# Moving pieces of ScalarE's and VectorE's hand-written order in an attention and feed-forward kernel

## The chip, the cores and the metric

One core of a Trainium2 chip runs the whole program. The metric is the device time in microseconds, the median of several runs; lower is better. The core has TensorE (PE; PEld are its weight loads), VectorE (DVE), ScalarE (ACT), GpSimd (POOL) and SyncE (SP). Each engine works through its own queue of instructions in order and waits on semaphores for what the others make. TensorE writes to eight banks of PSUM (`bank[0]` to `bank[7]`).

## The reference

Four batches (`B = 4`) of 512 tokens with 512 channels go through an attention layer and a feed-forward layer. Each is fed by a bidirectional recurrence (`cond`), whose gate is the layer's input x. Cut to what matters:

```python
def cond(r, k, v, w, u, time_emb):           # k = v = fside
    tf = sigmoid(sum(time_emb))
    decay = exp(-exp(w)) * (0.5 + 0.5 * tf)
    ek = exp(minimum(k, 30)); ekv = ek * v
    nf, df = forward scan of ekv and ek;  nb, db = the same backward
    euk = exp(minimum(u + k, 30))
    num = nf + nb - ekv + euk * v
    den = df + db - ek + euk
    return sigmoid(r) * num / maximum(den, 1e-8) * (0.8 + 0.2 * tf)

x = x + attention(cond(x, fside, fside, w1, u1, cond_512))    # 16 heads of 32, causal
h = cond(x, fside, fside, w2, u2, cond_512)
gate, up = q_act(h) @ q_w(w_gate).T, q_act(h) @ q_w(w_up).T   # blocks of 32 quantised
x = x + q_act(silu(gate) * up) @ q_w(w_down).T
```

## The kernel before

Channels lie on the partitions: a tile of one batch is `[128, 4, 512]`, `CJ = 4` rows of 128 channels by 512 tokens. After a setup (to about 180 us) in which the feed-forward weights are rounded, the program runs four turns, one for each batch, with everything written out by hand in each engine's queue. `turn(b, more)` exists once for each engine; `more` is false in the last turn. There is no scheduler: the order of the calls is the order of the instructions.

**A turn's attention part.** The 16 heads are four groups `g` of four. TensorE first makes scores by query (`scores(b, g, k)`, L1357, six slots `k` a group, in banks 0 to 3). VectorE takes the row maxima of each slot (`maxima`, L1056) and splits them (`split_maxima`). TensorE transposes them (L1371), ScalarE copies them from bank 2 (`copy_maxima`, L539), and only with this copy does TensorE make the scores again by key (`scores_by_key(b, g, n)`, L1390 to 1393, twelve steps `n`, in banks 4 and 5 in turn). ScalarE makes exponentials of them (`exps(b, g, first, last)`, L546). Step `n` of the keys waits for the exponential `n - 2`. Among the steps of a group stand the score slots of the next one, and a slot waits for the maxima of the slot two before. Then come the products with the values (`weigh_values`, L1408), the reciprocal of the sums on ScalarE (`sum_reciprocal`, L580 and L582) and `normalise` on VectorE (L1076 to 1080). The operands of the scores lie in two `stacks`, filled by DMAs that SyncE and GpSimd issue (L318), each for two of the four heads. `late_high_parts` (ScalarE, L523) and `late_lows` (VectorE, L1069) split the queries and keys of groups 2 and 3; the first waits until all four heads of the other stack have landed, since it overwrites what those DMAs read. `copy_values` (L507) takes the projected values out of PSUM.

**The recurrence** runs beside that, one row `u` of 128 channels after another: `u` 0 to 3 for attention, 4 to 7 modulo 8 for the feed-forward, and `u` 8 to 11 are rows of the next batch. In a row VectorE does `cap` (L920), ScalarE `cap_exp` (L431), VectorE `forward` (a product, L932, and two scans, L933 and L936), ScalarE `weigh` for each scan (L449), VectorE `backward` (two scans, L950) and `add_own` (L959, L961, L964) with ScalarE's `own_exp` (L440); ScalarE makes the reciprocal of `den` in three activations (L464, L471, L479), and VectorE's `finish` (L974 to 984) the quotient. `load_k` (L456) issues the DMA of a later row. A function `live` drops rows that don't exist, so the last turn has no rows 4 to 11 on some of these calls.

**The output projection.** `project_out(b, j, ...)` (L1419) makes the four output rows `j`, four matmuls each, in the order: groups 0 to 2 of row 0, of row 1, group 3 of row 0, groups 0 to 2 of row 2, group 3 of row 1, and so on. Row 0 is thus ready with the 7th matmul, row 1 with the 11th, row 2 with the 15th, row 3 with the 16th. VectorE adds them to x (L1261). ScalarE makes the tanh of each row (L676) behind a table load (L419). VectorE's `join(j)` (L1253, L803, L1256) multiplies it to the recurrence's quotient and collects the block maxima; then `act_scales` and `round_acts` quantise (L833 is the last instruction), and TensorE begins the gate and up products (L1524), having projected the next batch's values and first queries and keys meanwhile (L1323, L1331).

## Time and profile before

| | before |
|---|---|
| median of 3 runs | 902.48 us (902.01 to 903.86) |
| profiled execution, its own time | 902.48 us |
| its span | 900.7 us |
| TensorE busy | 757.4 us, 84% |
| VectorE busy | 772.7 us, 86% |
| ScalarE busy | 468.3 us, 52% |
| GpSimd busy | 73.8 us, 8% |

The span is the time from the first to the last instruction; some 1.8 us lie around it. A row of a timeline has the start, the duration, the engine, the line, the instruction with the tiles that it writes and reads, and in brackets how long the engine was idle before it and whose work ended that. The ends of matmuls are modelled.

### The profile page before, as it was taken

What the parts mean: (1) busy time and instruction counts of PE and PEld (TensorE: products, weight loads), DVE (VectorE), ACT (ScalarE), POOL (GpSimd) and SP (SyncE); (2) the same over time, 40 slices, a digit from 0 to 9 for tenths busy, and PEclk for the clock granted to TensorE, in tenths of its full rate; (3) what the DMA queues carried; (4) which work ended last, traced back from release to release, by engine and by line L of the source; (5) the groups of instructions that cost most, each with busy time, mean ns of one, the idle gap of its engine ahead of it and who ended that gap; (6) DMA issues with size and microseconds to landing.
All of it is one profiled execution on the core that took longest, in us unless ns stands there. A gap on an engine that the chain in (4) does not pass through costs nothing.

```text
span 900.7 us, 10845 instructions
## 1 busy us (share of the span) xinstructions
PE 757.4 (84%) x3985; PEld 388.7 (43%) x3985; DVE 772.7 (86%) x1122; ACT 468.3 (52%) x710; POOL 73.8 (8%) x149
## 2 busy tenths in 40 slices
PE   4667649298789999988899999887999999989696
PEld 1222224145444444455444444554444444654584
DVE  4999999998999879989998799899987897443787
ACT  4965645348566362485763623856645325353340
POOL 1000000111100002111000021110000121100000
PEclk9786778699999999999999999999999999999797
DMA  9623310445400003754000028640000185400001
GB/s 335 247 84 105 105 58 17 88 110 157 109 13 24 1 12 94 199 152 118 13 24 1 12 64 219 162 107 22 24 2 12 29 206 131 102 1 1 1 1 47
DMA packets 30820, 72.27 MB, mean 80 GB/s; under 512 B 5808, under 2 KB 6832, under 8 KB 28976
## 3 DMA queue, kind: packets, MB, share of 16 engines
q1 hardware_dynamic: 19584, 46.67, 17.4%
q0 software_dynamic: 6144, 16.79, 7.9%
q10 hardware_dynamic: 5040, 8.14, 2.8%
q8 instruction: 31, 0.51, 0.2%
q14 instruction: 21, 0.17, 0.1%
HBM read 33.82 MB, written 4.19 MB: 42 GB/s over the span
## 4 chain that ended last, share of the span: by engine, by line
PE 51%; DVE 30%; issue 7%; ACT 6%; DMA 3%; POOL 1%; SPq 1%; ACTq 0%; DVEq 0%
PE bank L1524 9%; PE bank L1331 7%; PE bank L1419 6%; PE bank L1408 5%; PE bank L1536 5%; PE bank L1323 4%; DVE negmax L1056 4%; PE bank L1390 3%; PE bank L1435 3%; DMA stacks<-rows 2%; PE bank L1357 2%; ACT region L546 2%; DVE num L950 2%; PE bank L1392 2%; DVE fn L936 1%
## 5 line engine op out<-in xcount | busy, mean ns | idle before, releaser
L318 POOL DMA_DIRECT2D stacks<-rows x128 | 69.8, 553 | 707.5 <-DVE region L833 346.6
L546 ACT ACTIVATE region<-bank 128x384 f32<-128x384 f32 (+1 forms) x192 | 95.8, 523 | 59.1 <-PE bank L1393 56.5
L1056 DVE TENSOR_REDUCE negmax<-bank 128x4 f32<-128x512 f32 (+2 forms) x96 | 98.6, 1035 | 30.1 <-PE bank L1360 17.3
L1390 PE MATMUL bank<-stacks 128*128 128x512 f32 (+3 forms) x256 | 105.3, 417 | 20.4 <-ACT region L546 20.0
L1331 PE MATMUL bank<-h,wqkv 128*128 128x512 f32 x256 | 115.1, 601 | 4.2 <-DVE region L1284 4.2
L1357 PE MATMUL bank<-stacks 128*128 128x128 f32 (+3 forms) x256 | 77.2, 395 | 13.4 <-DVE negmax L1056 7.8
L1392 PE MATMUL bank<-maxrow,pick 128*128 128x512 bf16 (+3 forms) x256 | 81.4, 318 | 0.0
L1331 PEld LDWEIGHTS bank<-h,wqkv 128*128 128x128 f32 x256 | 48.4, 193 | 61.4 <-issue 55.4
L1390 PEld LDWEIGHTS bank<-stacks 128*128 128x128 f32 x256 | 50.1, 196 | 50.0 <-ACT region L546 40.3
L1323 PE MATMUL bank<-wqkv,h 128*128 128x512 f32 x128 | 60.9, 620 | 4.7 <-DVE h L984 4.7
L1577 PE MATMUL bank<-region,ident 128*128 128x512 f32 x64 | 48.8, 921 | 12.4 <-DVE identb L887 12.4
L1393 PE MATMUL bank<-hide_kq,identb 128*128 128x128 bf16 x256 | 57.1, 223 | 0.0
L1419 PE MATMUL bank<-rows,wo 128*128 128x512 f32 x128 | 56.0, 595 | 0.0
L1357 PEld LDWEIGHTS bank<-stacks 128*128 128x128 f32 x256 | 45.4, 198 | 23.3 <-issue 11.1
L1408 PE MATMUL bank<-region,v_sb 128*32 128x128 f32 (+3 forms) x512 | 49.6, 444 | 4.1 <-ACT region L546 2.7
L1408 PE MATMUL bank<-region,ones 128*32 128x128 f32 (+3 forms) x512 | 48.7, 439 | 0.0
L1284 DVE TENSOR_TENSOR region<-bank,region 128x1024 f32<-128x1024 f32 x24 | 29.3, 1219 | 21.6 <-PE bank L1524 21.6
L1524 PE MATMUL bank<-region,gate_q 128*128 128x512 bf16 x192 | 45.4, 379 | 0.0
L1524 PE MATMUL bank<-region,up_q 128*128 128x512 bf16 x192 | 45.4, 379 | 0.0
L464 ACT ACTIVATE rec<-den 128x512 f32<-128x512 f32 x32 | 20.2, 631 | 46.4 <-DVE den L961 45.8
L1536 PE MATMUL bank<-region,down_q 128*128 128x512 bf16 x192 | 42.4, 379 | 0.0
L693 ACT ACTIVATE region<-bank 128x1024 f32<-128x1024 f32 x24 | 24.6, 1023 | 33.7 <-PE bank L1524 33.7
(178 smaller groups left out, 1484.1 us busy)
## 6 DMA issues: line engine op xcount, KB each, us to landing
stacks<-rows SPq DMA_DIRECT2D x128, 128.0 KB, 4.0
stacks<-rows POOLq DMA_DIRECT2D x128, 128.0 KB, 4.7
kt<-in_fside ACTq DMA_DIRECT2D x30, 256.0 KB, 3.3
region<-in_w_gate SPq DMA_DIRECT2D x4, 1024.0 KB, 11.0
h<-in_x SPq DMA_DIRECT2D x4, 1024.0 KB, 5.7
xt<-in_x SPq DMA_DIRECT2D x4, 1024.0 KB, 7.5
region<-in_w_up SPq DMA_DIRECT2D x4, 1024.0 KB, 5.6
region<-in_w_down SPq DMA_DIRECT2D x4, 1024.0 KB, 4.7
```

The lines of the kernel that those rows point to most:

```text
L318: eng.dma_start(stacks[HD * r:HD * r + HD, at:at + 2, i, :].bitcast(F32), rows[mine, q:k + 1:k - q, :]).then_inc(stacked[s][i], 16)
L546: nc.scalar.activation(probs[:, i, P_AT[tiles[0]]:P_AT[tiles[0]] + columns], bank[4 + n % 2][:, 0:columns], ACT.Exp, scale=SCALE).then_inc ...
L1056: nc.vector.tensor_reduce(o, scored, AX_X, ALU.max, negate=True).then_inc(max_taken, 1)
L1323: mm = nc.tensor.matmul(value_bank(t)[:, :], h[:, j, P * t:P * t + P], wqkv[:, j, 2 * C:3 * C], start=(j == 0), stop=(j == CJ - 1), skip_g ...
L1331: mm = nc.tensor.matmul(qk_banks(g)[s][:, :], wqkv[:, j, C * s + P * g:C * s + P * g + P], h[:, j, :], start=(j == 0), stop=(j == CJ - 1))
L1357: nc.tensor.matmul(o[:, c:c + w], qs[s][:, i, P * t:P * t + P], ks[s][:, i, 0:w], start=(t >= 2 or i % 2 == 0), stop=False, skip_group_che ...
L1390: nc.tensor.matmul(o, ks[s][:, i, P * t:P * t + P], qs[s][:, i, P * t:T], start=True, stop=False, skip_group_check=True)
L1392: nc.tensor.matmul(o, pick[:, i, :], maxrow[:, s, P * t:T], start=False, stop=False, skip_group_check=True)
L1408: mm = nc.tensor.matmul(o[HD * i:HD * i + HD, P * t:T], w, probs[:, i, P_AT[t]:P_AT[t] + CAUSAL[t]], start=(t == 0), stop=(t == TT - 1), t ...
L1419: mm = nc.tensor.matmul(bank[j][:, :], wo[:, g, P * j:P * j + P], attn[g], start=(g == 0), stop=(g == GROUPS - 1), skip_group_check=True)
L1524: mm = nc.tensor.matmul(bank[4 * (f % 2) + o + i][:, :], w[:, j, at:at + P], xq[:, j, :], start=(j == 0), stop=(j == CJ - 1))
L1536: mm = nc.tensor.matmul(bank[j][:, :], down_q[:, 4 * c + f, P * j:P * j + P], inter_q[c][:, f, :], start=(n == 0 and f == 0), stop=(n == F ...
```

## The change

It moves calls in the queues of ScalarE and VectorE; no work is added or taken away, and the queues of TensorE, SyncE and GpSimd stay as they are. In detail:

1. At the start of every turn ScalarE's `copy_maxima(b, 0)` and `copy_values(b, (0,))` go behind `late_high_parts(b)` and the two `weigh(b, 3, ...)`.
2. In turns 0 to 2 the table load after the tanh of h goes ahead of `copy_maxima(b, 1)`.
3. The three activations of `reciprocals(b, 4)`, spread before among exponentials of group 1, stand in one piece, with `own_exp(b, 5)` behind them.
4. So do those of `reciprocals(b, 5)`, and with `own_exp(b, 6)` and `sum_reciprocal(b, 1)` they go ahead of the first exponential of group 2.
5. In turns 0 to 2 VectorE's `add_own(b, 8)`, `forward(b, 9, ...)` and `cap(b, 10)` go from ahead of the four evictions of the output projection to between them, and `join(0)` and `join(1)` stand behind evictions 2 and 3.

```diff
@@ -455,35 +455,19 @@
-            def floored(b, u):
+            def reciprocals(b, u):
...
-            def reciprocals(b, u):
-
-                floored(b, u)
-                logarithm(b, u)
-                inverse(b, u)
@@ -588,11 +572,11 @@
                 copy_raw(b, 2)
-                copy_maxima(b, 0)
                 late_high_parts(b)
-                copy_values(b, (0,))
                 weigh(b, 3, 0)
                 weigh(b, 3, 1)
+                copy_maxima(b, 0)
+                copy_values(b, (0,))
@@ -608,41 +592,30 @@
                     nc.scalar.activation(h[:, :, :], h[:, :, :], ACT.Tanh, scale=0.5).then_inc(tanh_ready, 1)
+                    table(6)
                 copy_maxima(b, 1)
-                if more:
-                    table(6)
                 cap_exp(b, 5)
                 sum_reciprocal(b, 0)
 
                 exps(b, 1, 0, 3)
                 load_k(b, 4)
-                floored(b, 4)
-                exps(b, 1, 3, 4)
-                logarithm(b, 4)
-                exps(b, 1, 4, 5)
-                inverse(b, 4)
-                exps(b, 1, 5, 6)
+                reciprocals(b, 4)
                 own_exp(b, 5)
-                exps(b, 1, 6, 9)
+                exps(b, 1, 3, 9)
...
                 load_k(b, 5)
-                floored(b, 5)
-
-                exps(b, 2, 0, 1)
+                reciprocals(b, 5)
+                own_exp(b, 6)
                 sum_reciprocal(b, 1)
-                exps(b, 2, 1, 2)
-                logarithm(b, 5)
-                inverse(b, 5)
-                exps(b, 2, 2, 3)
-                own_exp(b, 6)
-                exps(b, 2, 3, 4)
+
+                exps(b, 2, 0, 3)
                 weigh(b, 6, 0)
                 weigh(b, 6, 1)
-                exps(b, 2, 4, 9)
+                exps(b, 2, 3, 9)
@@ -1239,10 +1212,6 @@
                 backward(b, 8, 1)
-                add_own(b, 8)
-                forward(b, 9, 0)
-                forward(b, 9, 1)
-                cap(b, 10)
@@ -1259,14 +1228,20 @@
                     nc.vector.tensor_tensor(xt[:, j, :], bank[j][:, :], xt[:, j, :], ALU.add).then_inc(x2_ready, 1)
-                    if not more and j % 2:
-                        join(j - 1)
-                    if j == 1 and not more:
-                        join(1)
-                    if j == CJ - 2 and more:
-                        join(0)
+                    if not more:
+                        if j % 2:
+                            join(j - 1)
+                        if j == 1:
+                            join(1)
+                    elif j == 0:
+                        add_own(b, 8)
+                    elif j == 1:
+                        forward(b, 9, 0)
+                        forward(b, 9, 1)
+                        cap(b, 10)
+                    else:
+                        join(j - 2)
                 if more:
-                    join(1)
                     join(CJ - 2)
                 join(CJ - 1)
```

In the rows below the changed kernel's own line numbers stand; they are smaller by 16 to 27 for the same instruction.

ScalarE's queue at the start of turn 0, before (`maxrow` is the copy of the maxima, `rows` the high parts, `v_sb` the values, `fd` and `fn` the two scans, `region` the exponentials):

```order
L539 ACTIVATE maxrow<-bank 8x512
L523 ACTIVATE rows<-rows 128x2x512 x2
L507 ACTIVATE v_sb<-bank 128x512
L449 ACTIVATE fd<-fd,omd_all 128x511
L449 ACTIVATE fn<-fn,omd_all 128x511
L546 ACTIVATE region<-bank 128x512
L546 ACTIVATE region<-bank 128x384 x2
```

And in the change:

```order
L507 ACTIVATE rows<-rows 128x2x512 x2
L449 ACTIVATE fd<-fd,omd_all 128x511
L449 ACTIVATE fn<-fn,omd_all 128x511
L523 ACTIVATE maxrow<-bank 8x512
L491 ACTIVATE v_sb<-bank 128x512
L530 ACTIVATE region<-bank 128x512
L530 ACTIVATE region<-bank 128x384 x2
```

The copy of the maxima went from the first place to behind two high parts and two scalings.

VectorE's queue beside turn 0's output projection, before (`xt<-bank` is an eviction, `ratio` a join, the last `ek` the `cap`):

```order
L959 SCALAR_TENSOR_TENSOR ekv<-eu,kt 128x512
L961 SCALAR_TENSOR_TENSOR den<-eu,den 128x512
L964 TENSOR_TENSOR num<-num,ekv 128x512
L932 TENSOR_TENSOR ekv<-ek,kt 128x512
L933 SCALAR_TENSOR_TENSOR fd<-decay_all,ek 128x512
L936 SCALAR_TENSOR_TENSOR fn<-decay_all,ekv 128x512
L920 TENSOR_SCALAR ek<-kt 128x512
L1261 TENSOR_TENSOR xt<-bank,xt 128x512 x3
L1253 SCALAR_TENSOR_TENSOR ratio<-region,ratio 128x512
L803 TENSOR_SCALAR region<-ratio 128x512
L1261 TENSOR_TENSOR xt<-bank,xt 128x512
L1253 SCALAR_TENSOR_TENSOR ratio<-region,ratio 128x512
```

And in the change:

```order
L1230 TENSOR_TENSOR xt<-bank,xt 128x512
L932 SCALAR_TENSOR_TENSOR ekv<-eu,kt 128x512
L934 SCALAR_TENSOR_TENSOR den<-eu,den 128x512
L937 TENSOR_TENSOR num<-num,ekv 128x512
L1230 TENSOR_TENSOR xt<-bank,xt 128x512
L905 TENSOR_TENSOR ekv<-ek,kt 128x512
L906 SCALAR_TENSOR_TENSOR fd<-decay_all,ek 128x512
L909 SCALAR_TENSOR_TENSOR fn<-decay_all,ekv 128x512
L893 TENSOR_SCALAR ek<-kt 128x512
L1230 TENSOR_TENSOR xt<-bank,xt 128x512
L1222 SCALAR_TENSOR_TENSOR ratio<-region,ratio 128x512
L776 TENSOR_SCALAR region<-ratio 128x512
```

One eviction now stands ahead of `add_own` and one ahead of `forward`; the first join stands behind the third eviction, as it did.

ScalarE's queue at the start of turn 0's group 2, before (`rec` are the three activations of the reciprocal, `rsum` the two of the sums):

```order
L539 ACTIVATE maxrow<-bank 8x512
L456 DMA kt<-in_fside 128x512
L464 ACTIVATE rec<-den 128x512
L546 ACTIVATE region<-bank 128x512
L580 ACTIVATE rsum<-bank 128x512
L582 ACTIVATE rsum<-rsum 128x512
L546 ACTIVATE region<-bank 128x384
L471 ACTIVATE rec<-rec 128x512
L479 ACTIVATE rec<-rec,half_ln_gain 128x512
```

And in the change:

```order
L523 ACTIVATE maxrow<-bank 8x512
L456 DMA kt<-in_fside 128x512
L465 ACTIVATE rec<-den 128x512
L467 ACTIVATE rec<-rec 128x512
L469 ACTIVATE rec<-rec,half_ln_gain 128x512
L440 ACTIVATE eu<-kt,wu 128x512
L564 ACTIVATE rsum<-bank 128x512
L566 ACTIVATE rsum<-rsum 128x512
L530 ACTIVATE region<-bank 128x512
```

The reciprocal, the exponential of `kt` and the two of the sums stand ahead of the group's first exponential.

## Rows read from the trace of the kernel before

**Rows 1.** Windows of turn 0: length, PE, PEld, DVE, ACT, POOL busy (xinstructions), PEclk, DMA
```profile
181.00:277.00 96.00, 83.17 (x611) 47.05 (x610) 90.69 (x119) 61.79 (x108) 12.74 (x24) 0.98 0.37 94
277.00:306.00 29.00, 29.00 (x68) 12.57 (x68) 26.29 (x50) 13.87 (x22) 0.00 (x0) 1.00 0.02 9
```

**Rows 2.** Timeline, ScalarE, turn 1: start us, us, instruction, [idle before <-releaser]
```profile
378.70 0.59 ACT L539 ACTIVATE maxrow<-bank 8x512 bf16<-8x512 f32 x1 [2.89 <-PE bank L1371]
...
379.20 1.99 ACT L523 ACTIVATE rows<-rows 128x1024 fp32r<-128x1024 f32 x2
...
381.09 0.57 ACT L507 ACTIVATE v_sb<-bank 128x512 f32<-128x512 f32 x1
...
382.79 0.94 ACT L546 ACTIVATE region<-bank 128x512 f32<-128x512 f32 x2
```

**Rows 3.** Timeline, TensorE, the same stretch
```profile
380.02 0.79 PE L1390 MATMUL bank<-stacks 128*128 128x512 f32 x1
...
383.41 0.38 PE L1390 MATMUL bank<-stacks 128*128 128x256 f32 x1 [1.20 <-ACT region L546]
```

**Rows 4.** Line 318 on SyncE's queue, 372.5 to 373.3 us: its one DMA
```profile
L318 SPq DMA_DIRECT2D stacks<-rows x1: 987/987/987, 372.4 to 372.4; - x1
...
DMA to landing us min/median/max: 6.1/6.1/6.1
```

**Rows 5.** Timeline, VectorE, turn 1
```profile
394.42 1.22 DVE L1056 TENSOR_REDUCE negmax<-bank 128x2 f32<-128x1024 f32 x1 [1.77 <-PE bank L1360]
```

**Rows 6.** Timelines, ScalarE and TensorE, turn 1, ahead of group 1's keys
```profile
400.80 0.57 ACT L539 ACTIVATE maxrow<-bank 8x512 bf16<-8x512 f32 x1
...
403.15 0.48 PE L1357 MATMUL bank<-stacks 128*128 128x256 f32 x2
```

**Rows 7.** Timelines, TensorE turn 0; VectorE turns 1 and 3; TensorE turn 3
```profile
233.46 0.50 PE L1357 MATMUL bank<-stacks 128*128 128x512 f32 x1 [1.59 <-DVE negmax L1056]
...
252.68 0.50 PE L1357 MATMUL bank<-stacks 128*128 128x512 f32 x1 [1.40 <-DVE negmax L1056]
...
427.58 0.69 DVE L1076 TENSOR_TENSOR rows<-bank,rsum 128x512 f32<-128x512 f32 x1 [0.45 <-ACT rsum L582]
...
789.21 0.69 DVE L1076 TENSOR_TENSOR rows<-bank,rsum 128x512 f32<-128x512 f32 x1 [2.34 <-ACT rsum L582]
...
792.53 0.45 PE L1357 MATMUL bank<-stacks 128*128 128x384 f32 x1 [0.65 <-DVE negmax L1056]
```

**Rows 8.** Timeline, VectorE, turn 0, beside the output projection
```profile
282.47 0.67 DVE L959 SCALAR_TENSOR_TENSOR ekv<-eu,kt 128x512 f32<-128x512 f32 x1
...
284.44 0.69 DVE L932 TENSOR_TENSOR ekv<-ek,kt 128x512 f32<-128x512 f32 x1
...
287.83 1.28 DVE L1261 TENSOR_TENSOR xt<-bank,xt 128x512 f32<-128x512 f32 x2
...
289.92 0.69 DVE L1261 TENSOR_TENSOR xt<-bank,xt 128x512 f32<-128x512 f32 x1 [0.81 <-PE bank L1419]
...
290.63 0.69 DVE L1253 SCALAR_TENSOR_TENSOR ratio<-region,ratio 128x512 f32<-128x512 f32 x1
```

**Rows 9.** Timeline, ScalarE, the same stretch
```profile
287.42 0.72 ACT L449 ACTIVATE fn<-fn,omd_all 128x511 f32<-128x511 f32 x1
...
288.68 1.28 ACT L419 ACT_TABLE_LOAD   x1
...
289.97 1.67 ACT L676 ACTIVATE region<-xt 128x512 f32<-128x512 f32 x3
```

**Rows 10.** Timelines, TensorE and its weight loads, the same stretch
```profile
276.74 14.00 PE L1419 MATMUL bank<-rows,wo 128*128 128x512 f32 x32
...
305.93 1.60 PEld L1524 LDWEIGHTS bank<-region,gate_q 128*128 128x128 bf16 x8 [0.47 <-DVE region L833]
```

**Rows 11.** Windows of turn 1: length, PE busy (xinstructions), PEclk, DMA share, GB/s
```profile
413.80:417.20 3.40, 1.50 (x9) 1.00 0.82 193
417.20:420.60 3.40, 3.40 (x18) 0.50 0.42 96
```

More of the change, by code:

```diff
@@ L462, in floored @@
                 U = unit(b, u)[2]
+                n = batch_of(b, u)
                 act.wait_ge(summed, U + 1)
                 nc.scalar.activation(rec[:, :], den[:, :], ACT.Relu, bias=-DEN_FLOOR).then_inc(rec_ready, 1)
-            def logarithm(b, u):
-                if not live(b, u):
-                    return
-                act.wait_ge(rec_ready, 3 * unit(b, u)[2] + 1)
+                act.wait_ge(rec_ready, 3 * U + 1)
                 nc.scalar.activation(rec[:, :], rec[:, :], ACT.Ln, bias=DEN_FLOOR).then_inc(rec_ready, 1)
-            def inverse(b, u):
-                if not live(b, u):
-                    return
-                n = batch_of(b, u)
-                act.wait_ge(rec_ready, 3 * unit(b, u)[2] + 2)
+                act.wait_ge(rec_ready, 3 * U + 2)
                 nc.scalar.activation(rec[:, :], rec[:, :], ACT.Exp, scale=-1.0,
                                      bias=half_ln_gain[:, n:n + 1]).then_inc(rec_ready, 1)
-            def reciprocals(b, u):
-                floored(b, u)
-                logarithm(b, u)
-                inverse(b, u)
             for t, d in ((condb, cond), (wu[:, 0, :], w1), (wu[:, 1, :], w2), (wu[:, 2, :], u1), (wu[:, 3, :], u2)):
```

## The prediction

> **What bounds the kernel now.** I first read the busy time by stage [rows 1]. In the attention part of turn 0 VectorE works 90.7 of 96 us and TensorE 83.2. Neither is always busy, so the end is set by a chain that changes engine. From there to the feed-forward part TensorE is busy for all of 29 us. Then I read the timelines where the change moves work, and looked there for three things: what each engine is about to do, what it waits for, and who is queued behind it. Turns 0 to 2 repeat one pattern to within some tenths. Turn 3 has the same start, but only half of VectorE's load.
>
> At a turn's start ScalarE waits 2.89 us for the transposed maxima, copies them (L539, 0.59), and only then does the two high-part copies (L523), the value copy (L507) and the two scalings (L449); its first exponential follows at 382.79 [rows 2]. TensorE starts its scores by key at 380.02 [rows 3], and is stopped at 383.41, for 1.20 us, by that first exponential. Why aren't the high parts done in the 2.89 us of waiting? They need the four heads of the other stack. The last of those DMAs is issued at 372.4 and takes 6.1 us [rows 4], so it lands at 378.5, when the maxima are ready too (378.7).
>
> **Edit 1, `copy_maxima` and `copy_values` behind `late_high_parts` and two `weigh` (4 turns).** ScalarE starts the high parts at 378.6 instead of the maxima at 378.70. The pair takes 381.09 - 379.20 = 1.89 us. From 381.09 to 382.79 there are 1.70 us, of which the value copy holds some 0.5 and the scalings 1.2 [rows 2]. So the maxima are copied from 378.6 + 1.89 + 1.2 = 381.7 to 382.3. TensorE, which waits in order for this copy, starts at 382.4 instead of 380.02: a new wait of 2.4 us. Behind it ScalarE is sooner ready with the exponentials than before, so the stop of 1.20 at 383.41 goes: 2.4 - 1.2 = 1.2 us stay. Are these hidden behind VectorE? Its row maxima at 394.42 wait 1.77 us for TensorE [rows 5], so TensorE sets the pace up to there; VectorE can take up none of the 1.2. What comes later (the stack DMAs among it) is started by TensorE's steps and moves along. The least it could be is 0.9, if 0.3 of the 1.20 is only the modelled end of a matmul. I take 1.15 x 4 = **+4.6 us**.
>
> **Edit 2, the table load ahead of `copy_maxima(b, 1)` (3 turns).** The copy at 400.80 starts one load later. A load takes 1.28 [rows 9], so the copy ends at 400.80 + 1.3 + 0.57 = 402.67. Who needs it is the score group at 403.15 [rows 6]. The cover is 0.48 us, in the other turns 0.7 and 0.9: **0**. What follows the load on ScalarE starts when it did.
> A page speaks against this: the Trainium skill, "ScalarE: Activation LUTs", section "What ACT_TABLE_LOAD costs", counts 2.66 us for a switch, with a drain behind the load. By it the three covers would be overrun by 0.7, 0.9 and 0.5, and the sum would be 2.1 us higher. The trace has the next instruction 1.29 us after the start of the load [rows 9], so I go by that.
>
> **Edit 3, `reciprocals(b, 4)` in one piece (3 turns).** The order now spreads three 0.65 us activations and an exponential of k among four softmax exponentials. In one piece they hold back exponential 3 of group 1 by 1.8 us, and by hand, pass by pass, the last passes of that group by about 1.7. Before the next score slot TensorE waits 1.59 us for VectorE [rows 7], whose own work here has no input that comes later. The wait is eaten up, and at most 0.1 us is left per turn: **0**, up to +0.8 in all.
>
> **Edit 4, `reciprocals(b, 5)`, `own_exp(b, 6)`, `sum_reciprocal(b, 1)` ahead of group 2's exponentials.** The same cover: the delay of 1.9 us at the second exponential is down to 0.6 by the wait of 1.40 at 252.68 [rows 7]. And there is a gain: the softmax sums' reciprocal no longer stands behind an exponential. VectorE's `normalise` waited 0.45 us for it in turn 1 (0.17 in turns 0 and 2); these go. In turn 3, which has no reciprocals there, it waited 2.34, and held up a row maximum for which TensorE then waited 0.65 at 792.53; with an exponential that now comes sooner I count 0.9. Sum **-1.5 us** (bounds -0.3, if TensorE isn't helped, and -2.3, if all of turn 3's wait counts).
>
> **Edit 5, VectorE's `add_own(8)`, `forward(9)`, `cap(10)` between the evictions of the projection, and the joins behind (3 turns).** It is the dearest. Before, these seven instructions run from 282.47 to 287.83, while TensorE does 16 matmuls from 276.74 (14.0 us, so 0.86 each) [rows 8, 10]. The third eviction waits 0.81 to 289.92 for the 15th matmul, and the first join runs at 290.63.
> After: eviction 0 needs the 7th matmul, 289.92 - 8 x 0.86 = 283.0. Then `add_own`, 284.44 - 282.47 = 2.0, to 285.6. Eviction 1 needs the 11th matmul, 286.5, and ends at 287.1. `forward` and `cap`, 287.83 - 284.44 = 3.4, to 290.5. Eviction 2 to 291.1. Next on VectorE stands join 0, which needs the first tanh. On ScalarE that tanh is behind the scaling of `forward(9)`'s second scan, an exponential of `cap(10)` and a table load, which all wait in order. The scaling started 0.41 before `cap` ended (287.42 against 287.83), so now at 290.1; scaling to load is 1.26, load to tanh 1.29, one tanh 0.63 [rows 9]: 293.3. Join 0 starts at 293.3 instead of 290.63, **+2.7**. From it to the quantised input VectorE has no gap, before or after. TensorE already waited 0.47 for that input [rows 10], so it waits some 3.2 and passes all 2.7 on. Evicting x earlier helps nobody, since its reader is queued behind. 3 x 2.7 = **+8.1 us**. The bounds: 1.3 a turn, if the scaling and the exponential overlapped the load wholly; 3.2 if the matmuls' notices come later.
>
> **TensorE's clock.** The sum so far is 4.6 + 0 + 0 - 1.5 + 8.1 = +11.2 us. But it puts into TensorE's queue seven waits of 2.4 to 3.2 us that were not there. In turn 1 a stretch with a wait of 1.6 us and smaller ones (1.50 of 3.4 us busy) is followed by 3.4 us at half the granted clock, 1.2 instead of 2.4 GHz [rows 11]. TensorE then does in 3.4 us what takes 1.7. Inside attention VectorE mostly hides that; behind my new waits it doesn't, since TensorE is what sets the time there. I count 1.4 (part of the slow stretch falls into the wait) for each of the three waits of edit 5, and 1.2 for two of the four of edit 1: 4.2 + 2.4 = **+6.6**.
> The Trainium skill, "TensorE: Matmul & The Clock Gate", section "HAM oscillation — how this bites in real kernels", has only longer waits than these drop the clock. By it the 6.6 would be gone. Row 417.20 shows that shorter ones do here.
>
> **Sum.** Against the profiled execution, 902.48 us (span 900.7, 1.8 around it, and itself the median of the runs): +11.2 + 6.6 = +17.8, so 920.3; I say 920.
>
> **Rivals.**
> The clock stays up (12%): the waits come, the drops don't, 902.5 + 11.2 = 913.7. For it: not each wait in the trace brings one. Against: mine are longer than the 1.6 that did. This is also what the second page makes of it.
> Every one of the seven waits costs the full 1.7 (8%): 902.5 + 11.2 + 11.9 = 925.6.
> The waits of edit 1 are covered (6%): VectorE is so full that it absorbs them, 902.5 + 8.1 - 1.5 = 909.1. Against: VectorE's own wait of 1.77 [rows 5].
> The load has its drain (2%): the three overruns, 2.1 us, on top, 922.4.
> Faster (2%): one mechanism, the 2.89 us that ScalarE waits at a turn's start are filled. If the stack's DMAs landed 3.1 us sooner than [rows 4] show, the moved work would be done before the maxima come, and the stop of 1.20 would go without a new wait: -4.8 - 1.5 = -6.3. It decides the sign only if edit 5 costs under 2.1 us a turn; with it at nothing, 896.2. Between these, within 0.2%, I leave 2%.
> That the change doesn't do what it says: the queues hold the same instructions in the new places, so I give it nothing of its own.
>
> **How the numbers follow.** 920 with 915 to 925 has 68%; the rivals as said. The range takes 909 to 927: from the case of covered waits to the one of full drops with edit 3's bound. 0.2% or 1.8 us is what a measurement of this kernel can tell from no change. Faster 2%, same 2%, slower 96%.
>
> **What would show it.** Edit 1: ScalarE's maxima copy 3 us behind the transposes, TensorE idle 2.4 before its first scores by key, no stop before the third. Edit 5: VectorE's first join waiting over 2 us for a tanh, and TensorE 3.2 instead of 0.47 before the gate. Edit 4: no wait of `normalise(b, 1)`. Clock: more slow stretches, each behind such a wait. I'd be wrong if VectorE in the attention parts had less idle time than before, or if the gate started with no longer wait.

## The result, and the profile after

The changed kernel takes **917.42 us** (median of 4 runs, 915.83 to 919.13), the kernel before, timed again beside it, 902.78 (902.01 to 903.86). The ratio is 1.0162, with a 95% interval of 1.0139 to 1.0184: 1.6% slower, +14.6 us. The forecast was 920 us, the range 909 to 927. The profiled execution took 914.99 us with a span of 913.2, a little under all four; against the 900.7 of before it holds +12.5 of the 14.6.

The page of the profile after, its first lines and one group (busy, mean ns | idle before, releaser):

```profile
span 913.2 us, 10845 instructions
...
PE 759.0 (83%) x3985; PEld 391.3 (43%) x3985; DVE 772.7 (85%) x1122; ACT 471.0 (52%) x710; POOL 73.8 (8%) x149
...
L1499 PE MATMUL bank<-region,gate_q 128*128 128x512 bf16 x192 | 45.4, 379 | 6.9 <-DVE region L806 6.9
```

VectorE is busy for the same 772.7 us, TensorE and ScalarE for 1.6 and 2.7 us more than before, so most of the 12.5 us is waiting. More than half of them, 6.9 us, stand in one group, the gate's matmuls, in three equal waits.

Where the rest is shows best when each turn is cut at four instructions of TensorE: the transposes of group 0's maxima, the first matmul that weighs values, the first of the output projection, and the first of the gate. Each stage goes from the start of one to the start of the next, after minus before, in us:

| | to the first weighing (edit 1) | rest of attention (edits 2 to 4) | projection to gate (edit 5) | gate to next turn |
|---|---|---|---|---|
| turn 0 | +0.56 | -0.25 | +2.45 | +0.02 |
| turn 1 | +2.22 | -0.53 | +2.45 | +0.02 |
| turn 2 | +2.30 | -0.11 | +2.45 | +0.03 |
| turn 3 | +2.42 | -1.06 | 0.00 | +0.01 |
| sum | +7.5 | -1.95 | +7.35 | +0.1 |

The setup ahead of them was 0.46 us shorter; together 12.5.

**Edit 1.** ScalarE's timeline of turn 1, after, where [rows 2] stood before:

```profile
381.00 2.00 ACT L507 ACTIVATE rows<-rows 128x1024 fp32r<-128x1024 f32 x2 [2.87 <-DMA stacks<-rows]
382.91 0.71 ACT L449 ACTIVATE fd<-fd,omd_all 128x511 f32<-128x511 f32 x1
383.53 0.71 ACT L449 ACTIVATE fn<-fn,omd_all 128x511 f32<-128x511 f32 x1
384.14 0.57 ACT L523 ACTIVATE maxrow<-bank 8x512 bf16<-8x512 f32 x1
...
385.58 0.98 ACT L530 ACTIVATE region<-bank 128x512 f32<-128x512 f32 x2 [0.39 <-PE bank L1368]
```

and TensorE's: the transposes of turn 1 before, then, after, rows of turns 0 and 1 [rows 3]:

```profile
378.28 0.39 PE L1371 MATMUL bank<-identb,negmax_hl 128*8 128x128 bf16 x4 [0.38 <-DVE negmax_hl L1063]
```
```profile
198.59 0.50 PE L1365 MATMUL bank<-stacks 128*128 128x512 f32 x1 [1.77 <-ACT maxrow L523]
...
200.25 0.36 PE L1365 MATMUL bank<-stacks 128*128 128x256 f32 x1
...
380.60 0.39 PE L1346 MATMUL bank<-identb,negmax_hl 128*8 128x128 bf16 x4 [0.38 <-DVE negmax_hl L1036]
...
384.76 0.49 PE L1365 MATMUL bank<-stacks 128*128 128x512 f32 x1 [1.86 <-ACT maxrow L523]
```

ScalarE still has its idle time, 2.87 for 2.89, but now it is a DMA that ends it, and the maxima's copy stands behind four instructions. From the transposes to the first scores by key it is 384.76 - 380.60 = 4.16 us, where it was 380.02 - 378.28 = 1.74: later by 2.42, as forecast (2.4). The stop at the third pass is gone. From the first key matmul to the third pass it takes 200.25 - 198.59 = 1.66 us, where it took 383.41 - 380.02 = 3.39 [rows 3]. That gives back 1.73 us, not the 1.20 that the row before called idle. (In turn 1 of the changed kernel half clock falls into these passes, so turn 0 is the one to measure them in.)

**Edit 5.** VectorE beside the projection, turn 0 [rows 8]:

```profile
282.98 0.69 DVE L1230 TENSOR_TENSOR xt<-bank,xt 128x512 f32<-128x512 f32 x1 [0.57 <-PE bank L1394]
...
286.34 0.69 DVE L1230 TENSOR_TENSOR xt<-bank,xt 128x512 f32<-128x512 f32 x1 [0.87 <-PE bank L1394]
...
289.99 0.43 DVE L893 TENSOR_SCALAR ek<-kt 128x512 f32<-128x512 f32 x1
290.33 0.68 DVE L1230 TENSOR_TENSOR xt<-bank,xt 128x512 f32<-128x512 f32 x1
293.13 0.69 DVE L1222 SCALAR_TENSOR_TENSOR ratio<-region,ratio 128x512 f32<-128x512 f32 x1 [2.12 <-ACT region L649]
```

ScalarE, the same stretch [rows 9]:

```profile
289.92 0.72 ACT L449 ACTIVATE fn<-fn,omd_all 128x511 f32<-128x511 f32 x1 [0.39 <-DVE fn L909]
290.54 0.61 ACT L431 ACTIVATE ek<-ek 128x512 f32<-128x512 f32 x1
291.17 1.28 ACT L419 ACT_TABLE_LOAD   x1
292.47 1.67 ACT L649 ACTIVATE region<-xt 128x512 f32<-128x512 f32 x3
```

TensorE ahead of the gate, before and after [rows 10]; turns 1 and 2 have the same 2.29:

```profile
306.13 1.89 PE L1524 MATMUL bank<-region,gate_q 128*128 128x512 bf16 x8
```
```profile
308.43 0.55 PEld L1499 LDWEIGHTS bank<-region,gate_q 128*128 128x128 bf16 x4 [3.12 <-DVE region L806]
308.43 1.90 PE L1499 MATMUL bank<-region,gate_q 128*128 128x512 bf16 x8 [2.29 <-DVE region L806]
```

The first two evictions run earlier, and the tanhs come behind `cap` on ScalarE. The first join waits 2.12 us for one, and starts at 293.13. Counted from the start of the projection (276.60, before 276.74), `cap` ends 2.6 us later than before (290.42), and the join starts 2.64 us later. TensorE gets 2.45 of them. Its weight load, the row that [rows 10] show, waits 3.12 us where it waited 0.47.

**Edits 2 to 4.** The load and the maxima's copy of group 1 in turn 1 [rows 6], ScalarE:

```profile
405.46 1.28 ACT L419 ACT_TABLE_LOAD   x1
406.75 0.59 ACT L523 ACTIVATE maxrow<-bank 8x512 bf16<-8x512 f32 x1
```

The copy ends at 407.34, the score group that needs it starts at 407.60: still covered. The waits of `normalise(b, 1)` for the reciprocal [rows 7] are gone in all turns. In turn 3 VectorE comes to it with no wait where it waited 2.34:

```profile
800.50 0.68 DVE L1049 TENSOR_TENSOR rows<-bank,rsum 128x512 f32<-128x512 f32 x1
```

**The clock.** Windows of 3.4 us as in [rows 11]: length, TensorE busy, granted clock, DMA. First turn 1 with edit 1's wait and the stretch behind it, then turn 0 with the gate's:

```profile
382.70:386.10 3.40, 1.54 (x10) 0.99 0.00 0
386.10:389.50 3.40, 3.40 (x19) 0.50 0.05 11
...
305.20:308.60 3.40, 1.11 (x3) 1.00 0.00 0
308.60:312.00 3.40, 3.40 (x17) 1.00 0.00 0
```

Edit 1's wait is followed by half clock in turns 1 to 3 (from 386.1, 573.8 and 761.5 us), and in just these turns its stage costs 2.2 to 2.4 us instead of 0.56. The longer wait ahead of the gate is followed by full clock, three times.

### The profile page after: what moved, and what is told of

Same layout as the page of the kernel before. It is cut to its first block, busy times and chain, and to the rows that moved or that the text cites. A ratio compares the mean times of both kernels' runs of the same rounds, so it can differ in the third digit from the quotient of the medians.

```text
span 913.2 us, 10845 instructions
## 1 busy us (share of the span) xinstructions
PE 759.0 (83%) x3985; PEld 391.3 (43%) x3985; DVE 772.7 (85%) x1122; ACT 471.0 (52%) x710; POOL 73.8 (8%) x149
## 3 DMA queue, kind: packets, MB, share of 16 engines
q1 hardware_dynamic: 19584, 46.67, 17.1%
## 4 chain that ended last, share of the span: by engine, by line
PE 42%; DVE 34%; issue 8%; ACT 6%; DMA 6%; SPq 3%; POOL 1%; ACTq 0%; DVEq 0%
PE bank L1499 9%; DMA stacks<-rows 5%; PE bank L1394 5%; PE bank L1306 5%; PE bank L1511 5%; PE bank L1365 3%; PE bank L1383 3%; DVE negmax L1029 3%; SPq L318 3%; PE bank L1410 2%; PE bank L1367 2%; PE bank L1332 2%; ACT region L530 2%; DVE fn L909 2%; PE bank L1298 2%
## 5 line engine op out<-in xcount | busy, mean ns | idle before, releaser
L1332 PE MATMUL bank<-stacks 128*128 128x128 f32 (+3 forms) x256 | 79.8, 406 | 7.2 <-DMA stacks<-rows 4.8
L1365 PEld LDWEIGHTS bank<-stacks 128*128 128x128 f32 x256 | 51.8, 202 | 59.0 <-ACT region L530 38.5
L1332 PEld LDWEIGHTS bank<-stacks 128*128 128x128 f32 x256 | 47.8, 209 | 16.2 <-issue 11.0
```

The costliest lines, as they stand in the source:

```text
L1332: nc.tensor.matmul(o[:, c:c + w], qs[s][:, i, P * t:P * t + P], ks[s][:, i, 0:w], start=(t >= 2 or i % 2 == 0), stop=False, skip_group_che ...
L1365: nc.tensor.matmul(o, ks[s][:, i, P * t:P * t + P], qs[s][:, i, P * t:T], start=True, stop=False, skip_group_check=True)
```

## The experiments

They ran in three series, the first and the third on one chip and the second on another (edit 5 in half, with the tanhs first and with TensorE kept busy, and the scalings). Each is set against the kernel before of its own series (904.56, 904.15 and 904.91 us). The intervals are of 95%. A difference in bold is the ratio's, applied to that time; the two medians themselves differ by up to 1.0 us more or less than it says. Where a stage is named, it is that of the table above.

### One part alone

**Edit 1 alone:**

```
-                copy_maxima(b, 0)
                 late_high_parts(b)
-                copy_values(b, (0,))
                 weigh(b, 3, 0)
                 weigh(b, 3, 1)
+                copy_maxima(b, 0)
+                copy_values(b, (0,))
```

> Edit 1 alone (the maxima's and the values' copies of group 0 behind the two high-part copies and the two scalings, four turns), the rest as before. My theory: TensorE waits about 2 us ahead of its first scores by key, and loses the stop of 1.2 us at the third pass; 4 x 0.7 to 1.2 = +2.6 to +4.8 us without a slow clock, and where a stretch at half clock follows that wait (it did in three of the four turns of the changed kernel) about 1.4 more each: 907 to 910 us in all. Rival, VectorE absorbs the wait: 902.5, within 1 us of the kernel before. Rival, the loss of the changed kernel sits in edit 5 and its clock alone: under +2 us.

907.31 us, ratio 1.0034 (1.0023 to 1.0045): **+3.1 us**, at the lower end of what the waits alone should cost. Its stage took +0.44, +0.67, +2.32 and +0.75 us; the 2.32 is the one turn with half clock behind the wait. VectorE doesn't absorb it (the rival), but it is much less than the 7.0 on record (4.6 and 2.4 of clock).

**Edits 2 and 3 alone:**

```
+                if more:
+                    table(6)
                 copy_maxima(b, 1)
...
-                floored(b, 4)
-                exps(b, 1, 3, 4)
-                logarithm(b, 4)
-                exps(b, 1, 4, 5)
-                inverse(b, 4)
-                exps(b, 1, 5, 6)
+                reciprocals(b, 4)
                 own_exp(b, 5)
-                exps(b, 1, 6, 9)
+                exps(b, 1, 3, 9)
```

> Edits 2 and 3 alone (the table load ahead of the maxima's copy of group 1, and the reciprocals of row 4 in one piece). My theory: both are covered, by 0.48 to 0.9 us ahead of the score group and by TensorE's wait of 1.6 us for VectorE: 0 us, at most +0.8, so 902.5 to 903.3. Rival, a table load has a drain behind it: +2.1, so 904.6. Rival, the delayed exponentials aren't covered: 3 x 1.7 = +5, 907.5.

904.44 us, ratio 1.0004 (0.9994 to 1.0015): **+0.4 us**, no difference that can be measured. Both covers hold as far as that tells: the rivals, +2.1 and +5, lie outside the interval. In its profile turn 2 of that stage is 2.55 us longer, with 13.7 us at half clock where the kernel before has 3.4; turns 0 and 1 have +0.41 and +0.60.

**Edit 4 alone:**

```
-                floored(b, 5)
-
-                exps(b, 2, 0, 1)
+                reciprocals(b, 5)
+                own_exp(b, 6)
                 sum_reciprocal(b, 1)
-                exps(b, 2, 1, 2)
-                logarithm(b, 5)
-                inverse(b, 5)
-                exps(b, 2, 2, 3)
-                own_exp(b, 6)
-                exps(b, 2, 3, 4)
+
+                exps(b, 2, 0, 3)
...
-                exps(b, 2, 4, 9)
+                exps(b, 2, 3, 9)
```

> Edit 4 alone (reciprocals of row 5, the exponential of row 6 and the softmax sum's reciprocal ahead of group 2's exponentials). My theory: normalise(b, 1) no longer waits (0.45, 0.17, and 2.34 us in the last turn); -1.5 us, bounds -0.3 to -2.3: 900.2 to 902.2, likeliest 901. Rival, the delay of 1.9 us of the exponentials in turns 0 to 2 is not covered: +0.5 x 3 or more, so 903.5 to 906.

903.0 us, ratio 0.9978 (0.9968 to 0.9988): **-2.0 us**, against -1.5 on record. In turn 3 the attention part is 0.92 us shorter (0.9 on record); the changed kernel's two profiles have 1.06 and 1.21 there. Where the rest of the 2.0 lies isn't shown: in turns 0 to 2 the same stage reads +0.60, +0.07 and -0.43 us, and the place of the half clock in it differs from run to run.

**Edit 5 alone** (the four calls go from ahead of the evictions to between them; the last turn is as before):

```
+                    elif j == 0:
+                        add_own(b, 8)
+                    elif j == 1:
+                        forward(b, 9, 0)
+                        forward(b, 9, 1)
+                        cap(b, 10)
+                    else:
+                        join(j - 2)
```

> Edit 5 alone (VectorE's add_own 8, forward 9 and cap 10 between the evictions of the projection, the joins behind, three turns). My theory: join 0 waits for a tanh that stands behind cap 10's exponential; 2.4 us a turn, as in the trace of the changed kernel, +7.2, and TensorE waits 2.3 us or more ahead of the gate: 909.7 (908.7 to 911). With a stretch at half clock behind that wait, 1.4 more each, as I predicted: 914. Rival, the evictions that come earlier give a part back later in the turn: under +5.

915.02 us, ratio 1.0117 (1.0102 to 1.0132): **+10.6 us**, between the two cases of my own theory. Its stage is 2.68 us longer in each of three turns; 0.22 of that is a missing record (the gate's first matmul is not in this trace, so the stage seems to end later and the next to begin later), which leaves 2.46. And here the stretch behind the gate's wait does run at half clock, in all three turns. Windows of turn 0:

```profile
306.70:310.10 3.40, 0.89 (x3) 1.00 0.00 0
310.10:313.50 3.40, 3.40 (x9) 0.51 0.00 0
```

Gate to next turn is 1.47 us longer than before, 1.69 with the 0.22. The profiled run, 916.61, is the slowest of the five.

The parts add up to 3.1 + 0.4 - 2.0 + 10.6 = +12.1 us, with an uncertainty of some 2.1.

### What of edit 5 costs

**The eviction of row 0 ahead, the rest in one piece, joins where they were:**

```
-                add_own(b, 8)
-                forward(b, 9, 0)
-                forward(b, 9, 1)
-                cap(b, 10)
...
                     nc.vector.tensor_tensor(xt[:, j, :], bank[j][:, :], xt[:, j, :], ALU.add).then_inc(x2_ready, 1)
+                    if j == 0 and more:
+                        add_own(b, 8)
+                        forward(b, 9, 0)
+                        forward(b, 9, 1)
+                        cap(b, 10)
```

> Half of edit 5: VectorE evicts row 0, then does add_own 8, forward 9 and cap 10 in one piece, then evicts rows 1 to 3 with the joins where they were before. My theory, that the cost is the delay of cap 10, behind whose exponential ScalarE's table load and tanhs stand: cap 10 ends about 1.2 us later than before instead of 2.7 to 3.5, so join 0 comes some 1.2 us late, and 3 x 1.2 = +3.6 us; with the half clock behind the gate's wait in all three turns, up to +8. Rival, the joins' place behind all evictions makes the loss: under +1. Rival, any eviction put ahead costs the same as the whole edit: +10.

908.91 us, ratio 1.0054 (1.0039 to 1.0068): **+4.9 us**, between the whole edit and nothing. Timeline of VectorE:

```profile
287.50 0.43 DVE L920 TENSOR_SCALAR ek<-kt 128x512 f32<-128x512 f32 x1
287.85 1.50 DVE L1257 TENSOR_TENSOR xt<-bank,xt 128x512 f32<-128x512 f32 x2
290.65 0.69 DVE L1249 SCALAR_TENSOR_TENSOR ratio<-region,ratio 128x512 f32<-128x512 f32 x1 [1.30 <-ACT region L676]
```

`cap` and join 0 stand at the same us as before, but the projection began 1.3 us earlier, so both are 1.3 late (1.2 expected). The stage is 1.31 us longer in each turn, 1.09 without the 0.22 of the missing record, which this trace lacks too. That is 3.3 in all. No half clock follows at the gate. This profile's run, 905.22, is the fastest of the six, and what the others have more is not shown.

**Edit 5, and ScalarE's tanhs ahead of `cap(10)`'s exponential:**

```
-                weigh(b, 9, 0)
-                weigh(b, 9, 1)
-                cap_exp(b, 10)
...
                     table(18)
                     for j in range(CJ):
+                    if j == 2:
+                        weigh(b, 9, 0)
+                        weigh(b, 9, 1)
+                        cap_exp(b, 10)
```

> Edit 5 with one more move: ScalarE does its table load and the tanhs of rows 0 and 1 ahead of the scalings of row 9 and cap 10's exponential, so that no tanh stands behind cap 10. Theory: the cause is taken away, join 0 runs as soon as VectorE is done with cap 10 and the evictions; VectorE has the same work as before and about 0.5 us more of waits for matmuls: 0 to +0.6 us a turn, 904.5 to 906.5 where the kernel before has 904.5, and without half clock behind the gate. Rival, VectorE's waits for the matmuls between the evictions are the cost: about as slow as edit 5 alone, 913 to 916.

904.73 us, ratio 1.0010 (0.9998 to 1.0023): **+0.9 us** instead of +10.6. ScalarE and VectorE, turn 0:

```profile
288.61 1.28 ACT L419 ACT_TABLE_LOAD   x1
289.90 1.15 ACT L677 ACTIVATE region<-xt 128x512 f32<-128x512 f32 x2
...
292.30 1.28 ACT L431 ACT_TABLE_LOAD   x1
```
```profile
290.98 0.68 DVE L1258 TENSOR_TENSOR xt<-bank,xt 128x512 f32<-128x512 f32 x1
291.58 0.68 DVE L1250 SCALAR_TENSOR_TENSOR ratio<-region,ratio 128x512 f32<-128x512 f32 x1
```

The evictions stand where edit 5 puts them, VectorE's waits of 0.58 and 0.87 for matmuls are all there, and the join waits for nothing. The stage is 0.46 us longer, 0.24 without the missing record, not 2.45. So it is shown: the cost of edit 5 is that the tanhs queue behind an exponential whose input comes later. ScalarE even loads two tables more in a turn (at 292.30, and at 307.44 ahead of the gate's activations), and no stage is longer for it.

### The clock

**Edit 5, TensorE kept busy ahead of the gate:**

```
+                pe.wait_ge(x2_ready, b * CJ + 1)
+                for _ in range(2):
+                    nc.tensor.matmul(bank[0][:, :], wqkv[:, 0, 0:P], h[:, 0, :], start=True, stop=True, skip_group_check=True)
                 pe.wait_ge(xq_ready, b + 1)
```

> Edit 5 alone, and in its place where TensorE waits for the quantised input, two extra 128x512 f32 matmuls (0.86 us each) into a free bank, whose result nothing uses. Clock theory: the half clock that followed this wait in all three turns of edit 5 alone (310, 498 and 686 us, 1.7 us each) goes, though work was added: gate to down takes 39.6 us as in the kernel before instead of 41.3, -3 to -5 us against edit 5 alone, so 910 to 912. Rival, the clock has nothing to do with the wait: the same time as edit 5 alone (915) or more by what of the matmuls isn't covered (0.5 a turn, 916.5).

913.22 us, ratio 1.0112 (1.0097 to 1.0126): **+10.1 us**. The profile shows what the clock theory says:

```profile
306.96 1.88 PE L1517 MATMUL bank<-h,wqkv 128*128 128x512 f32 x4
309.63 1.67 PE L1529 MATMUL bank<-region,gate_q 128*128 128x512 bf16 x7 [0.79 <-DVE region L833]
```
```profile
306.70:310.10 3.40, 2.61 (x8) 1.00 0.00 0
310.10:313.50 3.40, 3.40 (x17) 1.00 0.00 0
```

No half clock in any of the three turns, and the stage behind is as long as before (-0.20, the missing record again). The times don't follow: 10.1 against 10.6 us is no difference within the intervals, and not the 3 to 5 expected. Nor is the whole cost of edit 5 found: its stage gives 3 x 2.46 = 7.4 us, and with no half clock at the gate some 2.7 more are still measured, twice the uncertainty of 1.3. What they are stays open; they too go when the tanhs are moved ahead.

**The changed kernel again, and the same with TensorE kept busy:**

> The changed kernel once more, on the chip of the other experiments. If the parts add up (+3.1 for edit 1, +0.4 for edits 2 and 3, -2.0 for edit 4, +10.6 for edit 5): +12.1, 916.5 where the kernel before has 904.4. If two of them make each other dearer, the +14.6 of the first measurement stays: 919. In the profiled run I look at whether half clock follows TensorE's wait ahead of the gate, as in edit 5 alone (three of three turns), or not, as in the first profile of the changed kernel (none of three).

918.99 us, ratio 1.0166 (1.0144 to 1.0188): **+15.0 us**, as in the first measurement. By its sum of parts it would be 12.1 ± 2.1, so the intervals touch; whether parts make each other dearer stays open. Its profile differs from the first one in the clock, here in turns 0 and 1:

```profile
306.70:310.10 3.40, 1.10 (x5) 1.00 0.00 0
310.10:313.50 3.40, 3.40 (x10) 0.50 0.00 0
496.00:499.40 3.40, 1.11 (x4) 1.00 0.00 0
499.40:502.80 3.40, 3.40 (x16) 1.00 0.02 5
```

The instructions and their order are the same. The wait ahead of the gate is 2.30, 2.29 and 2.29 us; half clock follows it in turns 0 and 2 (that stage: +1.72, +0.03, +1.55), and none in turn 1. Edit 1's waits have it in turns 1 and 3.

> The changed kernel, with two extra 128x512 f32 matmuls (0.47 us a record, four records) into a free bank where TensorE waits for the quantised input; nothing uses their result. Clock theory: where executions of the changed kernel have half clock behind this wait, the extra matmuls take it away, as they did in edit 5 alone; 1.7 us for each turn that had it, so 1 to 4 us less than the changed kernel's median of the same chip. Rival, the wait costs the changed kernel no clock in most of its executions, as in its first profile: no change, or up to +1 us for added work.

917.53 us, ratio 1.0140 (1.0116 to 1.0163): **+12.7 us**; 2.3 less than the changed kernel, in the direction of the clock theory, but within the uncertainty (2.9). Its profile has no half clock at the gate.

**Edit 1, TensorE kept busy:**

```
                 if n == 0:
+                    if g == 0:
+                        for _ in range(2):
+                            nc.tensor.matmul(bank[7][:, :], wqkv[:, 0, 0:P], h[:, 0, :], start=True, stop=True, skip_group_check=True)
                     pe.wait_ge(mt_copied, b * GROUPS + g + 1)
```

> Edit 1 alone, and two extra 128x512 f32 matmuls into a free bank ahead of TensorE's wait for the first group's maxima (1.9 us in edit 1 alone); nothing uses their result. Edit 1 alone measured +3.1 us, and in its profile one of the four waits was followed by half clock (570.7 us), after which the turn had lost 2.1 us instead of 0.3 to 0.8. Clock theory: the slow stretch goes and 4 x 0.3 to 0.8 = +2 to +3 us remain, 906 to 907 and a narrower spread. Rival, the wait itself is the whole cost and the clock's share is chance: as edit 1 alone, 907.5. Added work that isn't covered would give 908 or more.

908.62 us, ratio 1.0042 (1.0028 to 1.0056): **+3.8 us**, no better than edit 1 alone. No half clock behind the wait in any turn, yet its stage took +0.65, +0.50, +1.59 and +1.34. TensorE's transposes and ScalarE, turns 1 and 2:

```profile
378.11 0.39 PE L1371 MATMUL bank<-identb,negmax_hl 128*8 128x128 bf16 x4 [0.39 <-DVE negmax_hl L1063]
378.35 2.01 ACT L523 ACTIVATE rows<-rows 128x1024 fp32r<-128x1024 f32 x2 [2.71 <-DMA stacks<-rows]
...
561.99 0.39 PE L1371 MATMUL bank<-identb,negmax_hl 128*8 128x128 bf16 x4 [0.38 <-DVE negmax_hl L1063]
563.33 2.00 ACT L523 ACTIVATE rows<-rows 128x1024 fp32r<-128x1024 f32 x2 [3.81 <-DMA stacks<-rows]
```

So the high parts started 0.24 us behind the transposes in turn 1, and 1.34 in turn 2, when their DMA landed late. That explains every turn with edit 1 that has no half clock in this stage, 14 of 20 in five profiles. ScalarE's start lies from 0.30 us ahead of the transposes to 1.44 behind them, and the stage is that lag plus 0.25 us longer, from -0.04 to +1.70 us and +0.8 on average. Where half clock follows it is 1.6 more: in the changed kernel's first profile lags of 0.40, 0.49 and 0.59 went with +2.22, +2.30 and +2.42.

The order of the kernel before isn't free of this DMA, but it has cover: there the high parts start 0.92 us behind the transposes, and only what comes later than that costs. In the 36 profiled turns with the old order that happened four times, three times by 0.05 to 0.26 us and once by 0.81.

### Better than both

**The scalings into ScalarE's idle time:**

```
+                weigh(b, 3, 0)
+                weigh(b, 3, 1)
                 copy_maxima(b, 0)
                 late_high_parts(b)
                 copy_values(b, (0,))
-                weigh(b, 3, 0)
-                weigh(b, 3, 1)
```

> The kernel before, with only the two scalings of row 3 ahead of the copy of group 0's maxima: they fill part of the 2.9 us for which ScalarE waits there. Theory: the maxima's copy comes where it did or some tenths later, the first exponential 1.2 us sooner, so TensorE's stop of 1.2 us at the third pass shrinks: -0.9 to -1.2 us a turn, -4 us in all, 900 to 901 where the kernel before has 904.5. Rival, VectorE sets the pace through this part and the stop is covered: 904.5, no change. Rival, the scalings wait for VectorE's scans and hold up the maxima: +1 us a turn or more.

899.22 us, ratio 0.9957 (0.9945 to 0.9969): **-3.9 us** (2.8 to 5.0), as the theory had it. Its stage is 1.23 us shorter in all four turns, 4.9 in all, which is also the difference of the two medians.

**Both faster parts together** (the last diff, and edit 4):

> The kernel before with the two changes that were faster on their own: the two scalings of row 3 ahead of the copy of group 0's maxima (-3.9 us), and edit 4 (-2.0). They touch different stretches of a turn. Theory: they add up, -5.9, 898.5 where the kernel before has 904.4. Rival, both use the same slack of TensorE against VectorE, since VectorE is busy for 90.7 of 96 us: -4, 900.5.

897.57 us, ratio 0.9919 (0.9903 to 0.9936): **-7.3 us** (5.8 to 8.8). They add up, and this version beats both kernels. ScalarE, then TensorE, turn 1:

```profile
374.47 0.71 ACT L449 ACTIVATE fd<-fd,omd_all 128x511 f32<-128x511 f32 x1
375.08 0.71 ACT L449 ACTIVATE fn<-fn,omd_all 128x511 f32<-128x511 f32 x1
377.47 0.59 ACT L539 ACTIVATE maxrow<-bank 8x512 bf16<-8x512 f32 x1 [1.68 <-PE bank L1366]
...
380.33 0.94 ACT L546 ACTIVATE region<-bank 128x512 f32<-128x512 f32 x2
```
```profile
378.79 0.79 PE L1385 MATMUL bank<-stacks 128*128 128x512 f32 x1
...
380.96 0.38 PE L1385 MATMUL bank<-stacks 128*128 128x256 f32 x1
```

The scalings' inputs were ready, and they fill 1.2 of the 2.89 us. The maxima's copy isn't held up, and the third pass comes 2.17 us behind the first key matmul instead of 3.39.

## Why the prediction came out as it did

**The forecast** of 920 is 2.6 us above the result; the range and the sign hold. It is made of terms that missed in part.

**Edit 1, the step that failed.** The new wait was right: 2.4 forecast, 2.42 seen in that turn (1.7 to 3.5 over all profiles, as its DMA lands). What was mis-sized is the term "the stop of 1.20 at 383.41 goes: 2.4 - 1.2 = 1.2 us stay". What goes is 1.73 us, the difference between 3.39 and 1.66 from first to third pass. I took the idle figure of a row whose matmul ends are modelled, where the starts of two instructions would have told the time lost. Without half clock the stage is 0.8 us longer on average, a little below even my lower bound of 0.9, so the term should have been 4 x 0.8 instead of 4 x 1.15. Edit 1 alone measured +3.1, clock included.

**Edit 1's dependence on a DMA** I had only in a rival, and there as a gain. With the high parts ahead of the maxima, TensorE waits for the landing of the stack's last DMA, and pays its lateness one to one; in the order before it had 0.92 us of cover.

**Edits 2 and 3** are at 0, as forecast; +0.4 (-0.5 to +1.4) for both. The Trainium skill, "ScalarE: Activation LUTs", section "What ACT_TABLE_LOAD costs", would have had the next activation 2.66 us behind a switch, and, by an estimate from that figure, 2.1 us on the sum. The traces have it 1.29 us behind (405.46 and 406.75), and the run is below that sum.

**Edit 4** forecast -1.5, measured -2.0 (-2.9 to -1.1); the 0.9 of turn 3 is 0.9 to 1.2 in the profiles, and the rest of the gain is not located.

**Edit 5** forecast +2.7 a turn without the clock; join 0 is 2.64 late, and TensorE gets 2.45. The order of the queue and each step to the join was as described; 293.3 forecast for a join that ran at 293.13. The rest of 0.2 is at the gate itself: before, its first matmul starts 0.20 us behind its first weight load (306.13 and 305.93), after, at the same moment (308.43). The forecast of 3.2 instead of 0.47 for the weight load's wait came out at 3.12.

**The clock**, +6.6, was about right in sum, and wrong in its places; that the sum held is in part luck. I gave 1.4 to each of the gate's three waits, and 1.2 to two of edit 1's four. In the first profile of the changed kernel no wait at the gate had it and three of edit 1's had; in the second, two and two; in edit 5 alone, three of three. Where it came it cost 1.5 to 1.7 us, so the changed kernel's two profiles hold some 4.7 and 6.5 us of it behind the new waits. Without any half clock the parts come to 4 x 0.8 + 3 x 2.45 - 2.0 + 0.4 = 9.0 us, so 5.6 of the 14.6 are left, of the size of that term. That they are all clock is not shown, and two runs leave doubt: with TensorE kept busy ahead of the gate the changed kernel still measured +12.7, and edit 5 alone +10.1. "The clock stays up", 913.7, lies below all runs; every wait at full price, 925.6, above all.

The Trainium skill, "TensorE: Matmul & The Clock Gate", section "HAM oscillation — how this bites in real kernels", has only longer waits drop the clock, and by it the term would be gone. The traces disagree: 1.86, 2.30 and 2.51 us were followed by 0.50 or 0.51, though not each time.

## What to carry to other kernels

- An instruction that moves on one engine moves what stands behind it on the next. Follow the queue of the receiver up to the first instruction that someone else waits for: here an exponential that nobody missed delayed a table load, the tanhs, the joins and the gate, and moving the tanhs ahead of it took 10.6 us down to 0.9.
- Fill an engine's idle time with work whose input is there, and leave ahead of a short critical copy only that. The same two scalings were worth -3.9 us ahead of the maxima's copy without the high parts, while with the high parts the move cost +3.1.
- What an order costs is best read from the distance of two starts, not from the idle time that a row names.

## What the runs showed of the hardware that was not expected

The same program, with the same wait of 2.3 us in the same place, was followed by half clock in two turns of one execution and in none of another. What decides it the runs don't show. So a part of such a kernel's time differs from one execution to the next: at 1.5 to 1.7 us for each time, and seven such waits, two more or fewer of them are as much as the spread of the changed kernel's runs (915.83 to 919.13, and 918.10 to 921.72). How late one DMA lands is a second such part, 1.7 us from the earliest to the latest turn.

It happens too where no edit lies. In the stage from the first weighing of values to the output projection the kernel before has 3.4 us of half clock in turn 0 and 3.4 in turn 2. The profile of edit 1 alone has 10.2 there in turn 0, and the stage is 1.82 us longer; the one with the scalings moved has 17.1 in turn 2, and the stage is 3.37 us longer. One profile of such a kernel is thus no measure of a difference of 2 us, unless it is read stage by stage.

Work without use that fills the wait went with full clock in all ten turns in which it was profiled (3 at the gate in each of two kernels, 4 at edit 1), where 11 of the 25 unfilled waits of edit 1 and of the whole edit 5 were followed by half clock. But it saved no time that could be measured. It is no remedy; not to have the wait is one.
